# Step 0's first layer in float32 straight from SBUF products, with first-layer and second-layer weights prepared in another order

## What was changed

Step 0's x comes in seven loads instead of three, with two chunks of second-layer weights among them. Its products go to SBUF tiles of their own and into x1 by one float32 matmul per tile, with unsplit weights; nothing of step 0's z is split. The split of the first-layer weights is needed from step 1 on; its subtraction goes from VectorE to GpSimd. Of the second-layer chunks VectorE subtracts four (0, 1, 2, 4) instead of two and GpSimd six instead of eight; ScalarE rounds chunks 0 to 2 before x1, 3 and 4 after it, and 5 to 9 within tile 0. Three loads of biases become one, five warm-up matmuls replace eight, and sum_out0 of step 0 moves into tile 0.

```diff
-DVE_W1 = (2, 5)
+DVE_W1 = (0, 1, 2, 4)
+W1_BEFORE_X1, W1_AFTER_X1, W1_IN_TILE = (0, 1, 2), (3, 4), {2: (5, 6), 4: (7, 8), 6: (9,)}
-WARM, WARM_TAIL = 8, 6
+WARM, WARM_TAIL = 5, 6
...
-        FIRST_SLOTS = (0, 2, 5, XSLOTS)
+        FIRST_SLOTS = (0, 2, 3, 4, 5, 6, 7, XSLOTS)
+        SECOND_SLOTS = (0, 2, 5, XSLOTS)
...
-            for q in range(3):
+            for q in range(ZT):
                 load_x(0, FIRST_SLOTS[q], FIRST_SLOTS[q + 1], s_first[q])
+                if q in (3, 5):
+                    load_w1((3, 5).index(q))
+            sp.dma_start(consts_s[:, :], consts).then_inc(s_consts, 16)
             load_xn(0)
-            for q in range(CHUNKS):
-                sp.dma_start(w1_f[:, fields_of(q), :], w1_v[:, fields_of(q), :]).then_inc(s_w1[q], 16)
+            for q in range(2, CHUNKS):
+                load_w1(q)
                 if q == 5:
...
+            pe.wait_ge(s_w0, 1)
             for t in range(ZT):
-                sum_products(0, t)
+                rows = slice(0, P if t < FULL else NL)
+                pe.matmul(x1_ps[:, :], w0_a[rows, t, :], z_first[t][rows, :],
+                          start=(t == 0), stop=(t == FULL)).then_inc(s_sum0, 1)
...
+            plain_x(0)
+            act.wait_ge(s_w0, 1)
+            act.activation(w0_h[:, :, :], w0_a[:, :, :], ACT.Copy).then_inc(s_w0h, 1)
+            for q in W1_BEFORE_X1:
+                round_w1(q)
...
             round_x1(0)
-            for q in range(ZT - 2, CHUNKS):
+            for q in W1_AFTER_X1:
                 round_w1(q)
             for tile in range(NTILES):
...
+                    if tile == 0:
+                        for q in W1_IN_TILE.get(c, ()):
+                            round_w1(q)
...
+            for t in range(FULL):
+                dve.wait_ge(s_first[t], 16)
+                form_z(0, t, z_first[t])
+            for q in DVE_W1[:-1]:
+                low_w1(q)
             low_x1(0)
+            low_w1(DVE_W1[-1])
...
+            pool.wait_ge(s_w0h, 1)
+            pool.tensor_tensor(w0_l[:, :, :], w0_a[:, :, :], w0_h[:, :, :].bitcast(F32),
+                               ALU.subtract).then_inc(s_w0l, 1)
+            pool.wait_ge(s_first[ZT - 1], 16)
+            pool.tensor_tensor(z_first[FULL][0:NL, :], xa[0][0:NL, 1 + FULL, :], xa[0][0:NL, 2 + FULL, :],
+                               ALU.mult).then_inc(s_zp, 1)
             for q in POOL_W1:
```

More of the change, by code:

```diff
@@ L69 @@
 PLAIN_AT = FORM_AT[-1] + 6
-POOL_FORMS = (ZT - 1,)
-W0_PARTS = (slice(0, 2), slice(2, ZT))
-DVE_W1 = (2, 5)
+DVE_W1 = (0, 1, 2, 4)
 POOL_W1 = tuple(q for q in range(CHUNKS) if q not in DVE_W1)
-WARM, WARM_TAIL = 8, 6
+W1_BEFORE_X1, W1_AFTER_X1, W1_IN_TILE = (0, 1, 2), (3, 4), {2: (5, 6), 4: (7, 8), 6: (9,)}
+WARM, WARM_TAIL = 5, 6
 LAST_STEP = NTILES - TILES
@@ L117, in dve_through, with cin_kernel @@
     return ND * tile + CJ * max(0, tile - LAST_STEP) + fields_through(tile, c)
-def cin_kernel(nc, x_all, x_row, w0a, w0b, w1, w2, b0, b1, b2, out):
+def cin_kernel(nc, x_all, x_row, w0a, w0b, w1, w2, consts, out):
     with ExitStack() as ctx:
@@ L145, in cin_kernel @@
         w2_s = sb("w2_s", [P, FIELDS, HID])
-        b0_s = sb("b0_s", [P, 1])
+        consts_s = sb("consts_s", [P, HID + 2])
+        b1_row = consts_s[:, 0:HID]
+        b0_s = consts_s[:, HID:HID + 1]
+        b2_s = consts_s[:, HID + 1:HID + 2]
         b0_16 = sb("b0_16", [P, 1])
-        b1_row = sb("b1_row", [P, HID])
-        b2_s = sb("b2_s", [P, 1])
         b2_16 = sb("b2_16", [P, 1])
@@ L182, in cin_kernel @@
         s_w2 = sem("s_w2")
-        s_first = [sem(f"s_first{q}") for q in range(3)]
+        s_first = [sem(f"s_first{q}") for q in range(ZT)]
         s_second = [sem(f"s_second{q}") for q in range(3)]
@@ L227, in cin_kernel, with split_done @@
         block = ctx.enter_context(nc.Block())
-        z_two = [z[:, :], y[0][:, :, :].rearrange("p j h -> p (j h)")]
-        z_first = [prod[POOL_FORMS.index(t)][:, :, :].rearrange("p j h -> p (j h)") if t in POOL_FORMS
-                   else z_two[t % 2] for t in range(ZT)]
+        z_first = [a[:, :, :].rearrange("p j h -> p (j h)") for a in prod + acc_a] + [out0[:, STEP:2 * STEP]]
         CHAIN = NA + 1
         DIAG_LOADS = 16 * 2 * TILE_B
-        FIRST_SLOTS = (0, 2, 5, XSLOTS)
+        FIRST_SLOTS = (0, 2, 3, 4, 5, 6, 7, XSLOTS)
+        SECOND_SLOTS = (0, 2, 5, XSLOTS)
         LANDED = {1: 1, 2: 1, 3: 1, 4: 2, 5: 2, 6: 2}
         def formed(g, t):
-            return ZT * g + t + 1 - (len(POOL_FORMS) if g else 0)
+            return ZT * g + t + 1 - min(g, 1)
+        def split_done(g, t):
+            return ZT * (g - 1) + t + 1
         def filled(tile, c):
@@ L263, in _, with load_w1 @@
             sp.dma_start(w0_a[:, :, :].rearrange("p g m -> p (g m)"), w0a).then_inc(s_w0_in, 16)
-            for q in range(3):
+            w1_v = w1.rearrange("k (j h) -> k j h", h=HID)
+            def load_w1(q):
+                sp.dma_start(w1_f[:, fields_of(q), :], w1_v[:, fields_of(q), :]).then_inc(s_w1[q], 16)
+            for q in range(ZT):
                 load_x(0, FIRST_SLOTS[q], FIRST_SLOTS[q + 1], s_first[q])
+                if q in (3, 5):
+                    load_w1((3, 5).index(q))
+            sp.dma_start(consts_s[:, :], consts).then_inc(s_consts, 16)
             load_xn(0)
-            w1_v = w1.rearrange("k (j h) -> k j h", h=HID)
-            for q in range(CHUNKS):
-                sp.dma_start(w1_f[:, fields_of(q), :], w1_v[:, fields_of(q), :]).then_inc(s_w1[q], 16)
+            for q in range(2, CHUNKS):
+                load_w1(q)
                 if q == 5:
-                    load_x(1, FIRST_SLOTS[0], FIRST_SLOTS[1], s_second[0])
+                    load_x(1, SECOND_SLOTS[0], SECOND_SLOTS[1], s_second[0])
             for q in range(1, 3):
-                load_x(1, FIRST_SLOTS[q], FIRST_SLOTS[q + 1], s_second[q])
+                load_x(1, SECOND_SLOTS[q], SECOND_SLOTS[q + 1], s_second[q])
             sp.wait_ge(s_clear, 4)
@@ L315, in sum_products @@
                 par = (g + t) % 2
-                pe.wait_ge(s_zl, ZT * g + t + 1)
-                if t == 0 and g > 0:
+                pe.wait_ge(s_zl, split_done(g, t))
+                if t == 0:
                     pe.wait_ge(s_out0, g)
+                if g == 1 and t == 0:
+                    pe.wait_ge(s_w0l, 1)
+                    pe.wait_ge(s_w0h, 1 + 2)
                 if t < FULL:
@@ L371, in _ @@
             last.then_inc(s_warm, 1)
+            pe.wait_ge(s_w0, 1)
             for t in range(ZT):
[L373 to L379, removed]
-                sum_products(0, t)
+                rows = slice(0, P if t < FULL else NL)
+                if t < FULL:
+                    pe.wait_ge(s_z, t + 1)
+                else:
+                    pe.wait_ge(s_zp, 1)
+                pe.matmul(x1_ps[:, :], w0_a[rows, t, :], z_first[t][rows, :],
+                          start=(t == 0), stop=(t == FULL)).then_inc(s_sum0, 1)
             for tile in range(NTILES):
@@ L409, in _, with round_z @@
         def _(act):
-            def round_z(g, t, z=z[:, :]):
+            def round_z(g, t):
                 par = (g + t) % 2
[L412 to L417, removed]
+                act.wait_ge(s_z, formed(g, t))
+                act.wait_ge(s_sum0, ZT * g + t - 1)
                 rows = slice(0, P if t < FULL else LAST_ROWS)
@@ L432, in round_x1 @@
                 act.wait_ge(s_sum0, ZT * g + ZT)
-                act.activation(x1_h[g % 2][:, :], x1_ps[:, :], ACT.Identity, bias=b0_s[:, 0:1]).then_inc(s_x1h, 1)
+                act.activation(x1_h[g % 2][:, :], x1_ps[:, :], ACT.Identity, bias=b0_s).then_inc(s_x1h, 1)
             def weigh(tile, c):
@@ L478, in _ @@
             act.dma_start(w0_b[:, :, :].rearrange("p g m -> p (g m)"), w0b).then_inc(s_w0_in, 16)
[L479 to L497, removed]
+            plain_x(0)
[3 more added lines that the diff above has]
+                round_w1(q)
+            act.wait_ge(s_w0l, 1)
+            for rows in (slice(0, NL), slice(LOW_ROW, LOW_ROW + NL)):
+                act.activation(w0_l[rows, FULL, :], w0_a[rows, FULL, :], ACT.Copy).then_inc(s_w0h, 1)
+            act.wait_ge(s_consts, 16)
             round_x1(0)
-            for q in range(ZT - 2, CHUNKS):
+            for q in W1_AFTER_X1:
                 round_w1(q)
@@ L543, in form_z, with low_z @@
                 step.then_inc(s_z, 1)
-            def low_z(g, t, z=z[:, :]):
+            def low_z(g, t):
                 par = (g + t) % 2
-                dve.wait_ge(s_zh, ZT * g + t + 1)
+                dve.wait_ge(s_zh, split_done(g, t))
                 if t < FULL:
@@ L557, in low_x1 @@
                 dve.wait_ge(s_x1h, g + 1)
-                dve.scalar_tensor_tensor(out=x1_l[par][:, :], in0=x1_ps[:, :], scalar=b0_s[:, 0:1],
+                dve.scalar_tensor_tensor(out=x1_l[par][:, :], in0=x1_ps[:, :], scalar=b0_s,
                                          in1=x1_h[par][:, :].bitcast(F32), op0=ALU.add,
```

(27 more changed lines are left out.)

## The program it belongs to

```python
def _cin_layer(X0, Xi, W, b):
    Wr = W.reshape(H, F0_, Fi)
    return jnp.einsum('hjk,bjd,bkd->bhd', Wr, X0, Xi) + b[None, :, None]

Xi, res = X0, []
for W, b in [(W0, b0), (W1, b1), (W2, b2)]:      # 128 outputs each
    Xi = _cin_layer(X0, Xi, W, b)
    res.append(Xi.sum(axis=2))
return jnp.concatenate(res, axis=1)
```

## Baseline

| what | value |
|---|---|
| time, median of 3 (range) | 1166.64 us (1166.33 to 1166.85) |
| profiled execution: its own time, its span | 1167.39 us, 1165.6 us |
| PE, POOL, DVE, ACT busy | 99%, 85%, 86%, 81% |
| chain that ended last | PE 94%, POOL 2% |
| PE from 0 to 22.3 us, granted clock | 15.68 us busy, 1.00 |
| PE from 31 to 40, 40 to 49, 49 to 58 us | 9.00, 7.27, 9.00 us busy |

### Profiler output for the unedited kernel

How to read it: one execution, slowest core, us unless ns; L and a number is a source line. 1 busy time by engine, 2 the same in 40 slices (tenths; PEclk the granted TensorE clock), 3 DMA queues, 4 the chain that set the end, 5 groups by cost and what they waited for, 6 DMA issues and landing times.

```text
span 1165.6 us, 21579 instructions
## 1 busy us (share of the span) xinstructions
PE 1152.4 (99%) x5478; PEld 960.2 (82%) x5478; DVE 998.9 (86%) x2987; ACT 942.5 (81%) x3135; POOL 992.7 (85%) x1067
## 2 busy tenths in 40 slices
PE   7999999999999999999999999999999999999998
PEld 4788888888888888888888888888888888888887
DVE  6899996999879897899978999799997999969985
ACT  6888886888778887788868888588985888958873
POOL 6899996999969998799978999689996999969994
DMA  9322220222211222112222212222112222112000
GB/s 338 131 88 90 91 90 5 89 88 90 91 27 70 88 89 91 65 42 79 89 88 91 65 32 88 87 91 91 55 43 85 90 91 91 26 66 90 10 22 39
DMA packets 53756, 92.44 MB, mean 79 GB/s; under 512 B 42624, under 2 KB 47104, under 8 KB 49408
## 3 DMA queue, kind: packets, MB, share of 16 engines
q1 hardware_dynamic: 53056, 90.54, 22.3%
q10 hardware_dynamic: 576, 0.53, 0.1%
HBM read 84.21 MB, written 1.57 MB: 74 GB/s over the span
## 4 chain that ended last, share of the span: by engine, by line
PE 94%; POOL 2%; SPq 1%; DMA 1%; DVE 1%; ACT 1%; issue 0%; POOLq 0%; DVEq 0%; ACTq 0%
PE y L312 24%; PE y L310 24%; PE y L311 24%; PE third L361 6%; PE x_ps L310 4%; PE x_ps L312 4%; PE x_ps L311 4%; PE third L310 2%; PE third L311 2%; PE third L312 2%; POOL acc_a L696 1%; SPq L260 1%; DMA xa<-x_all 1%; POOL w_l L721 1%; PE x_ps L323 1%
## 5 line engine op out<-in xcount | busy, mean ns | idle before, releaser
L696 POOL TENSOR_TENSOR acc_a<-acc_a,prod 128x512 f32<-128x512 f32 x508 | 665.4, 1310 | 101.9 <-ACT prod L449 67.3
L449 ACT ACTIVATE prod<-y,xn 128x128 f32<-128x128 f32 x2032 | 584.5, 379 | 155.2 <-PE y L312 143.7
L584 DVE SCALAR_TENSOR_TENSOR acc_d<-y,xn,acc_d 128x128 f32<-128x128 f32 x2192 | 621.4, 342 | 71.2 <-PE y L312 66.2
L310 PE MATMUL y<-w_h,x_h 128*128 128x512 f32 (+1 forms) x1280 | 501.2, 392 | 2.1 <-DVE x_l L558 1.8
L312 PE MATMUL y<-w_h,x_l 128*128 128x512 f32 (+1 forms) x1280 | 497.7, 389 | 0.0
L311 PE MATMUL y<-w_l,x_h 128*128 128x512 f32 (+1 forms) x1280 | 496.5, 388 | 0.0
L312 PEld LDWEIGHTS y<-w_h,x_l 128*128 128x128 f32 x1280 | 240.5, 188 | 50.4
L310 PEld LDWEIGHTS y<-w_h,x_h 128*128 128x128 f32 x1280 | 241.1, 188 | 47.7 <-DVE x_l L558 2.1
L311 PEld LDWEIGHTS y<-w_l,x_h 128*128 128x128 f32 x1280 | 241.4, 189 | 46.1
L449 ACT ACTIVATE acc_a<-y,xn 128x128 f32<-128x128 f32 x512 | 146.9, 375 | 37.9 <-PE y L312 33.2
L419 ACT ACTIVATE z_h<-z 128x512 fp32r<-128x512 f32 (+1 forms) x220 | 135.1, 614 | 3.7 <-DVE z L539 2.4
(11 more groups left out here) (56 smaller groups left out, 754.3 us busy)
## 6 DMA issues: line engine op xcount, KB each, us to landing
xa<-x_all SPq DMA_DIRECT2D x30, 2304.0 KB, 8.7
diag_h<-xn_h SPq DMA_DIRECT2D x256, 10.0 KB, 1.8
diag_l<-xn_l SPq DMA_DIRECT2D x256, 10.0 KB, 1.8
xn<-x_row SPq DMA_DIRECT2D x32, 80.0 KB, 8.3
w_s<-w SPq DMA_DIRECT2D x1, 2496.0 KB, 15.1
pair<-w SPq DMA_DIRECT2D x9, 256.0 KB, 10.2
xa<-x_all SPq DMA_DIRECT2D x2, 1024.0 KB, 11.7
xa<-x_all SPq DMA_DIRECT2D x2, 768.0 KB, 9.7
```

The lines of the kernel that those rows point to most:

```text
L310: pe.matmul(out_, w_h, m_h, start=start, stop=False)
L449: last = act.activation(dst[:, s, :], y[bank][:, s, :], ACT.Copy, scale=xn[g % 2][:, t, CJ * c + s:CJ * c + s + 1])
L584: step = dve.scalar_tensor_tensor(out=acc, in0=y[bank][:, s, :], scalar=x, in1=acc if f else b1_row[:, :], op0=ALU.mult, op1=ALU.add)
L696: return pool.tensor_tensor(out_, in0, in1, ALU.add)
```

## A guess before measuring

TensorE bounds the kernel almost everywhere, so the gain is the shift of GpSimd's last subtraction: 16.5 + 3.4 + 6.9 = 26.8 us against 27.9, 1.1 earlier, giving 1165.5 us. Range 1163.3 to 1167.2.

## Timing with the edit

Change in run time: +0.57%.

The changed kernel takes 1173.26 us (median, 1173.07 to 1173.76) against 1166.63 before (1166.05 to 1166.86): 1.0057 times as long, 95% interval 1.0046 to 1.0067. It is slower, by 6.6 us. Its profiled execution took 1173.22 us, with a span of 1171.4 against 1165.6.

A forecast was written before the change was run, and what follows sets the result against it.

The forecast's parts named there:

- The total over the start: First 45 us: the diagonals for pair_sums of tile 0 come 1.1 us earlier, as GpSimd's last subtraction does.
- x1 would come over 4 us sooner: Step 0's start: x1 rounded near 16.5 us against 21.3 before, so TensorE starts its chunks over 4 us sooner.
- GpSimd's last subtraction of second-layer weights: GpSimd before tile 0's diagonals: ends at 26.8 us against 27.9, and its shift is the whole gain.
- From the rounded x1 to the start of GpSimd's last five subtractions: ScalarE's work after x1 until chunk 5 is rounded: 0.52 + 0.52 + 0.6 + 1.12 + 0.52, about 3.4 us with gaps.
- the sum: End of GpSimd's last second-layer subtraction: 16.5 + 3.4 + 6.9 = 26.8 us.
- the subtractions: GpSimd's last five second-layer chunks: five subtractions at 1.37 us each, 6.9 us.
- The last float32 matmul of x1: TensorE, step 0's x1, between GpSimd's product and the rounding: about 0.9 us, an estimate.
- most of the head start turn into a longer wait: TensorE before tile 0's diagonals: most of the 4 us by which it starts sooner becomes waiting.
- The case named as the strongest way to slower: ScalarE held at plain_x or five roundings, GpSimd ends near 31 us, diagonals 3 us later: 1169.6 us; slower given 0.06.
- the change can only gain what it takes out of the first 45 us: Whole kernel: TensorE sets the time almost everywhere, so only the first 45 us can give a gain.
- the price of a longer wait: TensorE before tile 0's diagonals: the wait, 1.7 us before, grows, with no cost entered for it.
- the forecast 1.1 us: Start of the kernel: the gain from GpSimd's last subtraction ending at 26.8 us against 27.9.

## Looking back

### Why the prediction was wrong

- **The total over the start was right, in part by luck.** The prediction held that x1 would come over 4 us sooner, but that the gain would be only what GpSimd's last subtraction of second-layer weights gains, since pair_sums of tile 0 waits for diagonals that hang on it. It put x1 near 16.5 us and that subtraction's end at 26.8, 1.1 us earlier. Measured: 16.2 us and 26.64, and the product with the diagonals starts 1.13 us earlier (44.49 to 43.36) while TensorE's wait for it grows from 1.7 to 3.3 us. Two terms missed in opposite ways. From the rounded x1 to the start of GpSimd's last five subtractions 3.4 us were forecast and 4.3 measured, 0.8 of it ScalarE's wait for TensorE's first chunk, which the sum left out; the subtractions took 6.1 us instead of 6.9. The last float32 matmul of x1 was put at 0.9 us and took 1.14. Nor did most of the head start turn into a longer wait, as forecast: TensorE started its chunks 5.2 us sooner, but at a granted clock of 0.5 until 23.0 us, and reached the diagonals' wait only 2.8 us sooner. The case named as the strongest way to slower, ScalarE held up and the diagonals 3 us late, did not come.
- **The step that failed: "the change can only gain what it takes out of the first 45 us".** The prediction took the steps behind the start as unchanged, since their program is. They cost 5.2 us more: from the last x1 matmul of step 1 to that of step 31 it is 1067.5 us instead of 1062.3. **The main cause of the slower time is where the tensors lie in SBUF.** Merging three bias tensors took 32 bytes away, so that x, the diagonals, x1, z and all behind them start 32 bytes lower, and TensorE's 128x512 matmuls start further apart: by 2.7 ns on the mean where the low part of the second-layer weights meets the high part of x1 (231.6 to 234.3 ns), which is half of the 0.21 us that a short step loses, and by less in most others. An unused tensor of 32 bytes in the changed kernel brings it from 1173.3 to 1167.1 us, no different from the kernel before (ratio 0.9995, interval 0.9985 to 1.0004); the kernel before with 32 bytes less in front of the same tensors takes 1173.5 instead of 1167.2, and in its profiled execution 4.7 us of that lie in the steps (33.52 us a short one, as in the changed kernel, instead of 33.31), the rest in its start. In the changed kernel with the unused tensor, moving x1 by 32 bytes (and what lies behind it by 64) costs 3.9 us over the steps, moving the accumulators and all behind them by 32 nothing. Which tensors hold the other third of the 5.6 us is open, and why TensorE is slower with x1 there is not shown: the recorded weight loads are as long as before (188 ns).
- **A second, smaller miss: the price of a longer wait.** The prediction counted the longer wait for the diagonals as free, since TensorE only waits there. But behind the 3.3 us of it the granted clock was 0.5 for 3.4 us, where before, behind 1.7 us, the matmuls kept the 0.23 us spacing of the full clock. The way from the diagonals' product to the next x1 matmul took 3.61 us instead of 2.10, which eats the gain of 1.13: 1.13 - 1.51 = -0.38. With 14 matmuls put into the wait the clock stayed at 1.00, the way took 2.10 again, and the kernel 1172.0 us instead of 1173.3. The Trainium skill says in "TensorE: Matmul & The Clock Gate", section "What's actually happening", that the throttled state is the default and that activity releases it; the trace agrees, with 0.81 granted on the mean of this stretch without these matmuls and 1.00 with them.
- **Together.** 5.2 us from the steps and 0.4 at the start are 5.6 of the 5.8 us by which the profiled spans differ. With the addresses put back, what the change gains at the start and loses to the clock cancel, and it is worth nothing that can be measured. With the 14 matmuls the last x1 matmul of step 1 came 1.0 us sooner than before the change (48.7 against 49.7), so about the forecast 1.1 us is to be expected with both put right; that was not run.

### What to carry to other kernels

A change that adds, merges or drops a small tensor moves all tensors behind it, and can change the pace of a loop that it does not touch: compare the addresses of the two builds before reading a difference as the change's own, and hold them still with padding where one change is to be measured. Compare the time per repetition of the loop before looking for waits: a loss that returns in every step points to something that holds for all of them. And where TensorE's wait grows in front of its main work, look at the granted clock right behind it, not only at the wait; the same goes for work that was pulled forward, as the first chunks here ran at half clock for 5.9 us.

### What was not expected of the hardware

- 32 bytes in the start of the tensors cost 5.6 us of 1062 over the steps of the changed kernel (1061.9 to 1067.5) and 4.7 of the kernel before (1062.3 to 1067.0), about 0.5%, with the same instructions in the steps and the same recorded length of weight loads (188 ns). The start of the matmul's output and of its moving weights w1 did not change. The Trainium skill, "SBUF — State Buffer", section "Operand start alignment", tells which starts are allowed, multiples of the element's size, and says that its runs timed nothing; here both starts are allowed and differ in speed.
- The change of spacing is not confined to matmuls that read x1. With x1 moved by 32 bytes and z by 64, the matmul of z_l with w_h, which reads no x1, had its next start further away (227.1 to 234.6 ns on the mean, from the records), while the one of z_h with w_h came closer (233.4 to 231.0). Whether the moved z or the matmuls around it did this is not shown.
